# Graph stage: the third norm's moments from the gate product, a new order of stages, and later weight loads

### What does this kernel compute?

```python
# x: (64, 128, 128), adj: (64, 128, 128)
def graph(n, adj):                         # n = layernorm(x)
    X = heads(lrelu(n @ W_lin + b_lin)); q = heads(lrelu(n @ W_q)); k = heads(lrelu(n @ W_k))
    adj_h = adj[:, None] * sigmoid(einsum('bhxd,bhyd->bhxy', q, k) * scale)
    deg = sum(adj_h, -1); dis = where(deg > 0, deg ** -0.5, 0)
    Y = (dis[..., :, None] * adj_h * dis[..., None, :]) @ X
    return layernorm(Y) * ln_g + ln_b
def experts(n):                            # n = layernorm(x), the third norm
    probs = softmax(n @ gate_w + gate_b); top 2 of 8 experts, weights = their probs
    return sum over the 2 of weight * (gelu(n @ W1[e] + b1[e]) @ W2[e] + b2[e])
x = x + graph(layernorm(x), adj)
x = x + experts(layernorm(x))
```

### What does the change do?

The gate weights get 129 more columns: one of 1/128, which yields the mean, and 128 of the centring matrix, which yield the centred residual. ScalarE squares these 128 columns and sums them into the variance, and copies the mean; VectorE's statistics and aggregation for the third norm go. All engines run their stages in another order with other distances between pairs, PSUM banks are shared in another way (with waits told by `bank_free`), VectorE's routing code is cut into smaller stages, and its rings are deeper. The third norm's lag grows from 7 to 8 steps and the pipeline by one step. GpSimd makes all its constants before its first powers, each of which now covers only the columns in use. VectorE centres the weights after the first pair's statistics. The filler is issued at step 13, and the expert weights and biases at steps 16, 18 and 20.

```diff
-        gatewc = sb("gatewc", [D, E])
+        GW = E + 1 + D
+        gatewc = sb("gatewc", [D, GW])
+        squares = sb("squares", [P, 2, D])
...
-        DEG_LAG, AGG_LAG, RES_LAG = 4, 6, 7
+        DEG_LAG, AGG_LAG, RES_LAG = 4, 6, 8
...
-        pRank = bank[0]
-        pRT = bank[1]
         pA = bank[2][:, GD:2 * GD]
-        pYT = bank[3]
-        pNT = pK = bank[4]
-        pXT = pXN = bank[5]
-        pQ = pY = bank[6]
-        pD = pDT = pL = bank[7]
-
+        pD = bank[0]
+        pXN = bank[1]
+        pK = bank[3]
+        pXT = pYT = pRank = bank[4]
+        pQ = pDT = bank[5]
+        pNT = pY = pRT = bank[6]
+        pL = bank[7]
...
-        LAST = 15
+        LAST = 16
...
-        FILL_AT, WEIGHTS_AT = 3, 5
+        FILL_AT, W1_AT, W2_AT, B_AT = 13, 16, 18, 20
...
-                if j == WEIGHTS_AT:
+                if j == W1_AT:
 
                     sp_.dma_start(w1_sb[:, :].rearrange("p (e h) -> p e h", e=E), w1.rearrange("e p h -> p e h")).then_inc(s_w1, 16)
+                if j == W2_AT:
+
                     sp_.dma_start(w2_sb[:, :, :], w2.rearrange("e (c p) d -> p (e c) d", p=P)).then_inc(s_w1, 16)
+                if j == B_AT:
...
+            def bank_free(j, *tenants):
+
+                for ahead, *readers in tenants:
+                    if "own" in readers:
+                        batch_after(pe, "own", last_batch(j + ahead))
+                    elif 0 <= j + ahead < PAIRS:
+                        for name in readers:
+                            after(pe, name, j + ahead)
+                        return
+
             def norm_T(j):
 
+                bank_free(j, (-4, "yv"), (-6, "rT"), (-1, "nrmT"))
...
             def scores(j):
 
+                bank_free(j, (-1, "Do"), (-1, "att0"))
+                bank_free(j, (-2, "xs"), (-1, "att0"))
+                bank_free(j, (-1, "att1", "ed0"))
+                bank_free(j, (0, "k"), (-1, "att1"))
                 pe.wait_ge(s_adj[j % AR], arrived(j, AR))
-                after(pe, "ed0", j - 1)
-                after(pe, "yT", j - 3)
-                after(pe, "rT", j - 5)
-                batch_after(pe, "own", last_batch(j - 7))
...
             def logits(j):
 
+                bank_free(j, (-1, "lgs"))
                 after(pe, "rT", j)
-                after(pe, "deg", j + 4)
-                after(pe, "lgs", j - 1)
-                for g in range(G):
-                    last = mm(pL[:, g * E:(g + 1) * E], rT[:, j % 3, g, :], gatewc[:, :], start=True, stop=True)
+                for g in range(G):
+                    last = mm(pL[:, g * GW:(g + 1) * GW], rT[:, j % 3, g, :], gatewc[:, :], start=True, stop=True)
                 last.then_inc(S["Lp"], 1)
...
             for i in range(STEPS):
+                run(scores, i - 4)
+                run_batch(rank, i - 12)
+                run(project_q, i - 3)
+                run(residual_T, i - 8)
+                run(aggregate, i - 6)
+                run(project_k, i - 3)
+                run(x_back, i - 5)
+                run(aggregate_T, i - 6)
+                run(degree_rows, i - 4)
                 run(project_x, i - 3)
-                run(degree_rows, i - 3)
-                run(aggregate_T, i - 5)
-                run(scores, i - 2)
-                run(degree_T, i - 3)
-                run(norm_T, i - 1)
-                run(x_back, i - 4)
-                run(project_k, i - 1)
-                run(residual_T, i - 6)
-                run(logits, i - 7)
+                run(norm_T, i - 2)
+                run(logits, i - 8)
+                run(degree_T, i - 4)
...
-            def logits_out(j):
+            def residual_square(j):
 
                 s = j + RES_LAG
                 if j == 0:
                     act.wait_ge(s_iota, 1)
                 after(act, "Lp", j)
+                powers_after(act, s - MR)
+                for g in range(G):
+                    fn(squares[:, g, :], pL[:, g * GW + E + 1:(g + 1) * GW], ACT.Square, scale=float(D) ** -0.5,
+                       accum_out=mv[:, s % MR, 2, g, 1:2])
+                fn(rows[:, j * G:(j + 1) * G, C_MEAN], pL[:, 0:G * GW].rearrange("p (g c) -> p g c", c=GW)[:, :, E],
+                   ACT.Copy).then_inc(S["mv3"], 1)
+
+            def logits_out(j):
+
+                s = j + RES_LAG
                 powers_after(act, s)
                 after(act, "lgb", j - 3)
                 for g in range(G):
-                    last = fn(lgs[:, j % 3, g, :], pL[:, g * E:(g + 1) * E], ACT.Copy, scale=pw[:, s % PR, 2 * G + g:2 * G + g + 1])
+                    last = fn(lgs[:, j % 3, g, :], pL[:, g * GW:g * GW + E], ACT.Copy,
+                              scale=pw[:, s % PR, GH + 2 * G + g:GH + 2 * G + g + 1])
                 last.then_inc(S["lgs"], 1)
-                after(act, "mv3", j)
-                fn(rows[:, j * G:(j + 1) * G, C_MEAN], mv[:, s % MR, 2, :, 0], ACT.Copy)
-                fn(rows[:, j * G:(j + 1) * G, C_RSTD], pw[:, s % PR, 2 * G:3 * G], ACT.Copy).then_inc(S["node"], 1)
+                fn(rows[:, j * G:(j + 1) * G, C_RSTD], pw[:, s % PR, GH + 2 * G:GH + 3 * G], ACT.Copy).then_inc(S["node"], 1)
 
...
-                run(x_out, i - 7)
-                run(attention_1, i - 6)
-                run(norm_T, i - 5)
-                run(attention_0, i - 6)
-                run_batch(exp_parts, i - 12)
-                run(k_out, i - 5)
-                run(logits_out, i - 11)
-                run(q_out, i - 5)
-                run(aggregate_out, i - 8)
-                run(residual_T, i - 10)
-                run(norm, i - 4)
-                run(degree_out, i - 6)
+                run(attention_0, i - 5)
+                run(aggregate_out, i - 7)
+                run(residual_T, i - 9)
+                run(k_out, i - 4)
+                run_batch(exp_parts, i - 11)
+                run(q_out, i - 4)
+                run(logits_out, i - 10)
+                run(degree_out, i - 5)
+                run(x_out, i - 4)
+                run(residual_square, i - 9)
+                run(norm_T, i - 3)
+                run(norm, i - 2)
+                run(attention_1, i - 4)
...
-            def later_constants():
-                gp.memset(before[:, :], 1.0)
-                gp.memset(ones[:, :], 1.0)
...
+            gp.memset(before[:, :], 1.0)
+            gp.memset(ones[:, :], 1.0)
+            gp.memset(b2_bc[:, :], 0.0).then_inc(s_bz, 1)
...
+                if s < DEG_LAG:
+                    lo, hi = GH, GH + G
+                elif s < AGG_LAG:
+                    lo, hi = 0, GH + G
+                elif s < RES_LAG:
+                    lo, hi = 0, GH + 2 * G
+                elif s < PAIRS + DEG_LAG:
+                    lo, hi = 0, GH + 3 * G
+                elif s < PAIRS + AGG_LAG:
+                    lo, hi = GH + G, GH + 3 * G
+                else:
+                    lo, hi = GH + 2 * G, GH + 3 * G
+                a, z = (max(lo, GH) - GH) // G, (hi - GH) // G
                 if s < PAIRS:
                     after(pool, "mv1", s)
                 if s >= DEG_LAG:
...
                     after(pool, "mv2", s - AGG_LAG)
                 if s >= RES_LAG:
                     after(pool, "mv3", s - RES_LAG)
-                gp.tensor_tensor(ve[:, s % VR, 0:3 * G].rearrange("p (l g) -> p l g", l=3), mv[:, s % MR, :, :, 1],
-                                 eps_t[:, :].rearrange("p (l g) -> p l g", l=3), ALU.add).then_inc(s_ve, 1)
+                gp.tensor_tensor(ve[:, s % VR, GH + a * G:GH + z * G].rearrange("p (l g) -> p l g", g=G), mv[:, s % MR, a:z, :, 1],
+                                 eps_t[:, a * G:z * G].rearrange("p (l g) -> p l g", g=G), ALU.add).then_inc(s_ve, 1)
                 after(pool, "nrm", s - PR)
                 after(pool, "dis", s - PR - DEG_LAG)
                 after(pool, "res", s - PR - AGG_LAG)
                 after(pool, "node", s - PR - RES_LAG)
                 pool.wait_ge(s_ve, s + 1)
-                gp.tensor_tensor(pw[:, s % PR, :], ve[:, s % VR, :], neg_half[:, :], ALU.pow).then_inc(S["pw"], 1)
+                gp.tensor_tensor(pw[:, s % PR, lo:hi], ve[:, s % VR, lo:hi], neg_half[:, lo:hi], ALU.pow).then_inc(S["pw"], 1)
...
-                run(scatter, i - 15)
-                run(x_plus_b, i - 7)
-                if 0 <= i - 4 < PAIRS + RES_LAG:
-                    powers(i - 4)
-                if i == 4:
-                    later_constants()
+                run(scatter, i - 16)
+                run(x_plus_b, i - 6)
+                if 0 <= i - 3 < PAIRS + RES_LAG:
+                    powers(i - 3)
...
+            def centre_weights():
+
+                dve.wait_ge(s_par, 16 * 5)
+                dve.wait_ge(s_sums, 1)
+                for c, (w, centred) in enumerate(((wq_sb, wqc), (wk_sb, wkc), (wlin_sb, wlinc))):
+                    v.scalar_tensor_tensor(centred[:, :], bank[7][:, c * D:(c + 1) * D], -1.0 / D, w[:, :], ALU.mult, ALU.add)
```

(157 more changed lines are left out.)

98 lines of the change are left out of this document (46 added, 52 removed).

### What did one profiled run look like?

How to read it: one execution, slowest core, us unless ns; L and a number is a source line. 1 busy time by engine, 2 the same in 40 slices (tenths; PEclk the granted TensorE clock), 3 DMA queues, 4 the chain that set the end, 5 groups by cost and what they waited for, 6 DMA issues and landing times.

```text
span 494.9 us, 15975 instructions
## 1 busy us (share of the span) xinstructions
PE 404.6 (82%) x4179; PEld 329.4 (67%) x4179; DVE 407.1 (82%) x2018; ACT 295.0 (60%) x990; POOL 290.3 (59%) x288
## 2 busy tenths in 40 slices
PE   1287998898888888898888632699999999999990
PEld 1155776566566756566565431599999999999990
DVE  2024899999999999999999877599999999999980
ACT  1154776766667666776665221377666776766760
POOL 4905554686668766686667786055555555555552
PEclk9997999999999999999999655699999999999996
DMA  4783111121112212000000001322222222222000
GB/s 112 201 227 109 46 44 54 37 68 40 61 36 67 66 35 67 25 26 25 13 25 13 24 24 46 81 58 66 57 66 68 69 63 69 62 68 62 21 22 8
DMA packets 43708, 28.83 MB, mean 58 GB/s; under 512 B 7719, under 2 KB 41011, under 8 KB 43616
## 3 DMA queue, kind: packets, MB, share of 16 engines
q1 hardware_dynamic: 38656, 19.09, 14.7%
q0 software_dynamic: 4672, 8.67, 5.4%
q10 hardware_dynamic: 288, 0.00, 0.0%
HBM read 17.07 MB, written 11.85 MB: 58 GB/s over the span
## 4 chain that ended last, share of the span: by engine, by line
PE 32%; DVE 15%; issue 4%; POOL 2%; SPq 1%; DMA 0%; DVEq 0%; POOLq 0%
PE bank L573 14%; PE quad L566 9%; PE bank L566 7%; PE quad L584 2%; DVE held L919 1%; POOL pw L820 1%; DVE yg L988 1%; DVE st L1008 1%; POOL out_dram L858 1%; DVE rows L999 1%; DVE ix L1032 1%; DVE st L967 1%; DVE xs L952 1%; DVE mx L1028 1%; DVE seen_now L1061 0%
## 5 line engine op out<-in xcount | busy, mean ns | idle before, releaser
L858 POOL DMA_INDIRECT out_dram<-ro,goes_to x82 | 88.3, 1077 | 90.5 <-DVE goes_to L1203 86.2
L820 POOL TENSOR_TENSOR pw<-ve,neg_half 128x14 f32<-128x14 f32 x39 | 101.8, 2610 | 5.9 <-POOL ve L813 4.5
L840 POOL DMA_INDIRECT slots<-rows,slot x64 | 64.5, 1008 | 57.3 <-DVE slot L1103 40.1
L573 PE MATMUL bank<-w_sb,hT 128*128 x656 | 86.8, 276 | 0.0
L573 PEld LDWEIGHTS bank<-w_sb,hT 128*128 128x128 f32 x656 | 80.0, 193 | 0.1
L755 ACT ACTIVATE hT<-quad,b_T 128x128 f32<-128x128 f32 x164 | 51.4, 363 | 39.4 <-PE quad L566 38.9
L566 PE MATMUL quad<-xT,w_t 128*128 128x128 f32 x328 | 56.4, 296 | 2.2 <-DVE w_t L1181 1.2
L1181 DVE COPY w_t<-w_sb 128x256 f32 x164 | 41.0, 291 | 13.4 <-issue 12.5
L755 ACT ACTIVATE hT<-bank,b_T 128x128 f32<-128x128 f32 x164 | 51.3, 372 | 0.2 <-PE bank L566 0.2
L566 PE MATMUL bank<-xT,w_t 128*128 128x128 f32 x328 | 51.0, 279 | 0.0
L566 PEld LDWEIGHTS quad<-xT,w_t 128*128 128x128 f32 x328 | 43.7, 194 | 9.9 <-issue 2.2
(11 more groups left out here) (172 smaller groups left out, 1060.0 us busy)
## 6 DMA issues: line engine op xcount, KB each, us to landing
held<-slots SPq DMA_DIRECT2D x82, 68.0 KB, 1.9
xin<-in_x_dram SPq DMA_DIRECT2D x32, 128.0 KB, 2.5
adjin<-in_adj_dram SPq DMA_DIRECT2D x32, 128.0 KB, 2.2
slots<-filler SPq DMA_DIRECT2D x1, 1904.0 KB, 8.4
out_dram<-ro,goes_to POOLq DMA_INDIRECT x82
w_sb<-in_L_ffn_W_dram SPq DMA_DIRECT2D x1, 1024.0 KB, 7.6
slots<-rows,slot POOLq DMA_INDIRECT x64, 2.4
b_bc<-in_L_ffn_b_dram SPq DMA_DIRECT2D x1, 512.0 KB, 5.5
```

Source lines behind the costliest of these rows:

```text
L573: last = mm(bank[6 + u % 2][:, j * D:(j + 1) * D], hT[:, u % R2, j * KC + c, :], w2f[:, ds(offsets[u][j] + c * D, D)], start=(c == 0), sto ...
L820: gp.tensor_tensor(pw[:, s % PR, :], ve[:, s % VR, :], neg_half[:, :], ALU.pow).then_inc(S["pw"], 1)
L840: gp.indirect_dma_start(out=slots, out_offset=bass.IndirectOffsetOnAxis(ap=slot[:, g:g + 1], axis=0), in_=rows[:, g, :], in_offset=None, b ...
L858: gp.indirect_dma_start(out=out_rows, out_offset=bass.IndirectOffsetOnAxis(ap=goes_to[:, u % RIN, :].bitcast(u32), axis=0), in_=ro[:, u % ...
```

### How fast was the old version?

| what | value |
| --- | --- |
| time, median of 3 | 496.22 us (495.37 to 496.34) |
| the profiled execution's own time | 496.73 us |
| its span | 494.9 us |
| TensorE busy | 404.6 us (82%) |
| VectorE busy | 407.1 us (82%) |
| ScalarE busy | 295.0 us (60%) |
| GpSimd busy | 290.3 us (59%) |
| mean granted TensorE clock | 0.94 |

### Did it help?

The edit saved 10.1% of the run time.

The changed kernel takes 445.45 us (median of 4, 444.83 to 448.59) against 496.17 us before: ratio 0.899, 95% interval 0.8962 to 0.9019. That is 50.7 us faster; 472 us with a range of 458 to 486 had been predicted.

What follows compares the result with a forecast made beforehand. The prediction took VectorE to bound the steady graph stage, with the bound moving to TensorE. From 496 us it took 13 for cheaper pairs and 14 at the start, and added 3 for the drain: 472 us, range 458 to 486.

Steps and rivals of the forecast that it cites:

- VectorE bounds the steady part, and the bound moves to TensorE: Graph stage, steady part: VectorE, busy 47.8 of 50 us, sets the pace before; TensorE, needing 7.05 us per pair, after.
- 0.6 us, for the statistics: Steady part, VectorE: two statistics and two aggregations per pair go, 0.71 us, counted as 0.6 because neighbours overlap.
- The 6.75 us that the sum left to VectorE: Steady part: VectorE's need per pair after the change, from 7.4 us of work before.
- TensorE needs 7.05 us per pair, a pair costs 7.25: Steady part: TensorE's work rises from 6.7 us; with a little waiting a pair falls from 7.7, giving 13 us.
- The 0.35 us for 129 more columns: Gate product on TensorE: 129 columns add about 88 ns to each of four records per pair.
- 14 us come back at the start: Start: of VectorE's 19.5 us of input waits, about 14 are regained by moving loads to steps 13 to 20.
- The 8 us delay by GpSimd's constants: Start: constants made ahead of GpSimd's first powers delay those powers by some 8 us.
- The drain, +3 forecast: End of the graph stage: one more pipeline step in the drain costs 3 us.
- The rival: TensorE, with added work, waits as often as before, 8.1 us per pair; start gains nothing: about 508 us; slower 0.08.

### Why was the prediction wrong?

The direction was right and the size was not: 24 us were forecast, 50.7 came. The main cause of the measured time is that a pair of graphs costs 6.66 us in the middle of the graph stage instead of 7.95. From the first to the last pair's residual this is 36 of the 52 us of the span (on average 6.45 instead of 7.61 us per pair).

VectorE set the old pace: from 100 to 200 us it waited 0.2 us in all, and TensorE waited for it, 1.05 us at the longest. Taken from one start to the next, VectorE's operations filled 15.73 us per two pairs and now fill 13.33. Of the 2.40 us, 1.06 are the third norm's statistics and aggregations. The small routing operations take 1.91 us less, since most no longer stand right behind the operation whose result they read; an addition that GpSimd holds up takes 0.65 us more. TensorE, which no longer waits, now works 139.88 of the 140 us from 60 to 200 us, all at full clock.

The gain hangs on the places of VectorE's operations. With its dependent small operations put back into runs the changed kernel took 483.3 us, because TensorE then waited for one of them and mostly lost its clock behind the wait; with the third norm's statistics back on VectorE as well it took 499.2 us, so the whole gain was gone. Put back alone, the statistics cost 7.8 us (453.3 us).

- "VectorE bounds the steady part, and the bound moves to TensorE" was right. Four more records of the gate product per pair cost 0.47 us per pair, 12.2 us in all (457.6 us).
- The order of the stages had no term in the sum, and this is the step that failed most. Off VectorE's time per pair came only 0.6 us, for the statistics; that was near (0.53 us from start to start). The 0.95 us per pair that the spread routing operations save were put at nothing, without a reason. The 6.75 us that the sum left to VectorE lie near the measured 6.66 by luck: it began from 7.4 busy us, which leave out the gaps of about 0.1 us behind which a dependent operation starts, where a pair took 7.87 us from start to start.
- "TensorE needs 7.05 us per pair, a pair costs 7.25" is the term that was mis-sized. The 0.35 us for 129 more columns came from record durations (416 and 247 ns); start to start, the four records took 0.38 to 0.44 us with 8 columns and take 0.47 with 137, so under 0.1 us was added. With the wider product all of TensorE's work fits into 6.66 us.
- An operation's time is not its worth. Removing the statistics' 0.54 us per pair from the old kernel, with nothing in their place, gained 2.8 us; 31 pairs of 0.54 would have made it 17. Without the statistics in between, other operations stood right behind the result they read, and GpSimd held up the degree scale: 0.83 of 1.02 us per two pairs came back on VectorE itself.
- "14 us come back at the start" was 19.7. (The forecast's own terms, 19.5 us of waits less 8 for GpSimd's constants, make 11.5.) The late loads account for 7.5 (the first residual at 42.4 us with the loads early, 34.9 without; 6.5 us in the total). The 8 us delay by GpSimd's constants didn't exist: they run from 1.9 to 5.7 us, 1.2 us past the first mean (4.46 us), and the first power of 2 columns takes 0.73 us where that of 14 took 2.62. The degree scale of the first pair also stands two steps earlier in the order, ahead of inputs that it had to come behind; no run separates these.
- The drain, +3 forecast, came near: from the last residual to the plan it is 2.3 us longer. The plan and the expert stage, called unchanged, take 1.7 us more (193.7 instead of 192.0); no run asks why.
- The rival was that TensorE waits as often as before, 508 us (511 with the drain's 3 us, which its sum left out). It did not come, but it is the mechanism that makes the kernel slow when the order is disturbed: in the changed kernel with the small operations in runs TensorE waits 1.9 us per two pairs, the clock mostly falls behind it, and two pairs then take 3.4 us more.

What stays open: whether VectorE's new order could gain this without the new lags, banks and orders of the other engines. The start-to-start times divide VectorE's time, but no run takes the spread alone and keeps every hand-over early. Undoing VectorE's order lost 38 us, most of it by TensorE's wait and clock; spreading the routing operations in the old kernel lost 23, as GpSimd's scatter then waited for weights written late in the step. So the cost of the gaps between dependent operations is read from traces, and no run shows it by itself.

### What carries over to other kernels?

In a software pipeline of several engines a busy share near 95% does not tell what an operation's removal is worth: measure the start-to-start time of each operation, and take one operation away before its time is counted as gain. When an order is changed, ask of every result that another engine waits for where in the step it comes; here a hand-over that came 2 us late cost more per two pairs (2 to 3.4 us) than the spread of the small operations had saved (1.9 us), above all where TensorE then lost its clock. Spread chains of small dependent operations, but leave their heads and ends where the other engines need them.

### What did the runs show of the hardware?

**An operation of VectorE that needs the result of the one just before it starts about 0.1 us late.** In this kernel it waits for a semaphore that the one before raises. VectorE before (a chain in a run), then after (the same operations with others between):

```profile
159.11 0.34 DVE L1072 RECIPROCAL rn<-sn 128x32 f32<-128x32 f32 x1
159.56 0.19 DVE L1075 TENSOR_TENSOR ez<-sp,rn 128x32 f32<-128x32 f32 x1
```

```profile
154.04 0.35 DVE L1119 RECIPROCAL rn<-sn 128x32 f32<-128x32 f32 x1
154.31 0.10 DVE L1075 TENSOR_TENSOR eb<-ix 128x4 f32<-128x4 uint32 x1
...
154.49 0.19 DVE L1126 TENSOR_TENSOR ez<-sp,rn 128x32 f32<-128x32 f32 x1
```

The reciprocal holds VectorE 0.45 us before its own reader, and 0.27 us before another operation. The nine operations of this chain took 1.92 us before (159.11 to 161.03); after, the times from each to the next start sum to 1.05. The busy time leaves the gaps of the chain out: 1.54 of the 1.92 us count as busy.

**GpSimd holds up VectorE, and the profile shows it as VectorE's busy time.** After, VectorE and then GpSimd:

```profile
162.06 0.84 DVE L1113 TENSOR_TENSOR seen<-seen,seen_now 128x28 bf16<-128x28 bf16 x1
```

```profile
162.10 0.75 POOL L862 TENSOR_TENSOR xb<-xin,lnb_bc 128x256 f32<-128x256 f32 x1
```

An addition of 28 columns that takes 0.19 us elsewhere lasts 0.84 us, until GpSimd's addition ends at 162.85. Both read two tensors from SBUF. In the old kernel without the third statistics the degree scale, which also reads two tensors, lasts 0.55 us and ends with GpSimd's addition; with the gate product issued twice the 28-column addition took 0.61 us, and with the statistics back 0.38; each of them ends within 0.06 us of GpSimd's addition. The page "SBUF — State Buffer" of the Trainium skill (section "SBUF: two separate sides") says that VectorE with two SBUF inputs and a GpSimd operation that reads SBUF take a shared pair of ports as an exclusive lock, that whichever starts first gets it for the whole instruction, and that the other fully blocks. The trace agrees that one blocks until the other ends; which starts first it does not settle, as VectorE's record here begins 0.04 us ahead of GpSimd's and VectorE is the one held up. When I planned the experiments I had read the 0.84 us as slack; it is this hold-up.

**TensorE's clock can fall after a wait of about 2 us.** In the changed kernel with VectorE's small operations in runs TensorE worked 0.18 us from 155.40 to 157.40 us, and from 157.40 to 162.40 the granted clock was 0.66; in the old kernel with those operations spread it worked 0.10 us of 2.80, and the next 6.0 us ran at 0.50, the lower of its two levels (1.2 of 2.4 GHz). It did not fall each time: in the former kernel two of six waits of 1.87 us left it at 1.00. The old kernel, whose TensorE waits for at most 1.05 us from 100 to 200 us, kept 1.00. The page "TensorE: Matmul & The Clock Gate" of the Trainium skill (section "What's actually happening") says that the default state is throttled and activity releases the throttle. The falls behind the waits agree with it; what decides between the falls and the two waits without one, no run here shows.
